# Reordering the fused two-layer kernel: banks of one norm exchanged in the scan stage, matmul passes, GpSimd and decay work reordered, one block of the first attention's values later

## What was changed

- First attention: the fifth block of the next chunk's values (the second part of the function at L338's line) is issued after the preceding window's sums and values, no longer before them; in chunk 0 three matmuls whose result nobody reads are put in its old place.
- Norm of the last chunk in the scan (LN7, chunk 3): its centred data goes to bank 1 and its variance to bank 0, the other way round than before. The second matmul of tick 92 waits for the variance to be read (the Ln), the first of tick 93 for the norm's end; the first matmul of tick 92 waits for neither.
- The ticks of steps 32 and 47 are issued before the step's broadcast matmuls, those of 11 and 20 join the ones issued right behind them, and the sums of states follow these ticks.
- GpSimd's work of step 31 waits for the input product of step 32.
- ScalarE's eviction of z and the first four decays of chunk 2 come in step 29, before the activations of step 30's ticks.

```diff
--- before.py
+++ after.py
@@ -417,10 +417,12 @@
                         a0_project_pe(t, c - 1, (0, 1))
                     if c > 0 and w == 4:
                         a0_project_pe(t, c - 1, (2, 3))
-                    if c + 1 < NCH and w == 4:
-                        a0_v_pe(t, c + 1, 1)
+                    if c == 0 and w == 4:
+                        unread_pe(t, 3, 6)
                 if n > 0:
                     a0_values_pe(t, n - 1)
+                if c + 1 < NCH and w == 4:
+                    a0_v_pe(t, c + 1, 1)
             a0_project_pe(t, NCH - 1, (0, 1, 2, 3))
 
         def a0_square_act(a, c):
@@ -1514,12 +1516,14 @@
                 if k < 4:
                     if k == 0:
                         t.wait_ge(ln_free, 1 + (late_count(LN5[c // 2], c % 2) if i < NCH else chunk_count(LN8[c])))
-                        if i == 4:
-                            t.wait_ge(ln_free, 1 + chunk_count(LN7[3]))
                     x = XN[:, chunk(c)]
+                    if g == 4 * F1_TICKS + 1:
+                        t.wait_ge(ln_free, 1 + chunk_count(LN7[3]))
                     ring_free(t, i, 2 * k)
                     t.matmul(PS[:, ring_bank(i, 2 * k), :], w1T[:, k * P:(k + 1) * P], x, start=True,
                              stop=True).then_inc(f1_gate, 1)
+                    if g == 4 * F1_TICKS:
+                        t.wait_ge(ln_log, chunk_root(LN7[3]))
                     ring_free(t, i, 2 * k + 1)
                     t.matmul(PS[:, ring_bank(i, 2 * k + 1), :], w2T[:, k * P:(k + 1) * P], x, start=True,
                              stop=True).then_inc(f1_gu, 1)
@@ -1718,8 +1722,6 @@
             if u + 1 < NU:
                 inputs_pe(t, u + 1)
             outputs_pe(t, u)
-            if u % 4 == 0 and u > 0:
-                states_pe(t, u // 4 - 1)
 
         def decay_act(a, u0):
 
@@ -1809,6 +1811,8 @@
         def step_pool(g, u):
 
             behind_scan(g, u)
+            if u == 2 * DS - 1:
+                g.wait_ge(m_dbx, u + 2)
             if u % 4 == 3:
                 pair_pool(g, u // 4, 0)
             elif u % 4 == 0 and u >= 4:
@@ -1917,7 +1921,7 @@
             return ticks_by(u) - (0 if u in IDLE_STEPS else 2 if u in DOUBLE_STEPS else 1), ticks_by(u)
 
         TAIL = ticks_by(NU - 1)
-        TICKS_LEAD = (7, 25, 36, 50)
+        TICKS_FIRST, TICKS_LEAD = (32, 47), (7, 11, 20, 25, 36, 50)
         assert ticks_by(19) == 3 * F1_TICKS and ticks_by(37) == 4 * F1_TICKS
         LN5_TICK = 16
 
@@ -1945,9 +1949,13 @@
             inputs_pe(t, 0)
 
             for u in range(NU):
+                if u in TICKS_FIRST:
+                    f1_pe(t, *ticks(u))
                 step_pe(t, u)
                 if u in TICKS_LEAD:
                     f1_pe(t, *ticks(u))
+                if u % 4 == 0 and u > 0:
+                    states_pe(t, u // 4 - 1)
                 if u == 1:
                     t.wait_ge(x_f1, 2)
                     chunk_center_pe(t, 1, 3, XR)
@@ -1996,11 +2004,11 @@
                     chunk_center_pe(t, 0, 3, XR)
                 if u == 41:
                     t.wait_ge(ln_free, 1 + chunk_count(LN6[3]))
-                    chunk_center_pe(t, 3, 0, XN)
+                    chunk_center_pe(t, 3, 1, XN)
                     t.wait_ge(x_m, 2)
                     chunk_var_pe(t, LN8[0], 0, 6)
                 if u == 42:
-                    chunk_var_pe(t, LN7[3], 3, 1)
+                    chunk_var_pe(t, LN7[3], 3, 0)
                 if u == 44:
                     m_project_pe(t, 3, 0, 2)
                 if u == 45:
@@ -2012,7 +2020,7 @@
                     chunk_center_pe(t, 1, 3, XR)
                 if u == 50:
                     chunk_var_pe(t, LN8[1], 1, 6)
-                if u not in TICKS_LEAD:
+                if u not in TICKS_FIRST and u not in TICKS_LEAD:
                     f1_pe(t, *ticks(u))
                 if u == 3 * DS - 1:
                     f1_pe(t, ticks_by(u), ticks_by(u) + PAUSE)
@@ -2107,7 +2115,6 @@
                 if u == 29:
                     m_x_silu_act(a, 2)
                     m_softplus_act(a, 2)
-                if u == 30:
                     m_evict_z_act(a, 2)
                     decay_act(a, 32)
                 if u == 32:
@@ -2121,10 +2128,10 @@
                 if u == 40:
                     chunk_square_act(a, LN8[0], 0, 3)
                 if u == 41:
-                    chunk_square_act(a, LN7[3], 3, 0)
+                    chunk_square_act(a, LN7[3], 3, 1)
                     chunk_root_act(a, LN8[0], 0, 6)
                 if u == 42:
-                    chunk_root_act(a, LN7[3], 3, 1)
+                    chunk_root_act(a, LN7[3], 3, 0)
                 if u == 44:
                     m_evict_xdt_act(a, 3)
                     m_z_silu_act(a, 2)
@@ -2207,7 +2214,7 @@
                 if u == 42:
                     chunk_scale_dve(v, LN8[0], 0, 3, XN)
                 if u == 43:
-                    chunk_affine_dve(v, LN7[3], 3, 0)
+                    chunk_affine_dve(v, LN7[3], 3, 1)
                 if u == 45:
                     m_conv_dve(v, 3)
                 if u == 46:
```

## The computation

```python
x = x + _L0_attn_a_ref(_layernorm(x), ...)   # dilated window attention, 16 heads, normalised q and k
x = x + _L0_ffn_ref(_layernorm(x), ...)
x = x + _L0_attn_b_ref(_layernorm(x), ...)   # gated linear scan
x = x + _L0_ffn_ref(_layernorm(x), ...)
x = x + _L1_attn_a_ref(_layernorm(x), ...)   # full attention with decay
x = x + _L1_ffn_ref(_layernorm(x), ...)      # silu(w1 x) * (w2 x), gelu(h1), gelu(h2), w3
x = x + _L1_attn_b_ref(_layernorm(x), ...)   # selective scan, 16 states
x = x + _L1_ffn_ref(_layernorm(x), ...)

# the selective scan, for each token
dA = jnp.exp(dt_t[..., None] * A)
hstate = dA * hstate + dt_t[..., None] * B_t[:, None, :] * x_t[..., None]
y_t = jnp.sum(hstate * C_t[:, None, :], axis=-1)
s_t = jnp.mean(hstate * jax.nn.sigmoid(sg_t)[:, None, :], axis=1)
```

## The kernel as it stood

| what | before |
|---|---|
| median of three runs | 1106.72 us |
| profiled execution, its own time | 1106.86 us |
| span of its profile | 1105.1 us |
| PE / DVE / ACT / POOL busy | 94% / 67% / 62% / 15% |
| PE busy in 870 to 900 us, 900 to 930 us, 930 to 960 us (30 us each) | 26.34, 24.41, 28.20 us |
| DVE busy in the same | 28.45, 25.26, 26.88 us |
| granted TensorE clock in 900 to 930 us, and in 930 to 960 us | 0.94, 1.00 |
| PE busy and granted clock in 30 to 60 us (first attention) | 25.29 us, 0.94 |
| two w1 matmul passes of a tick (L1521, x2) at the full clock | 1.02 us |

### Its profile

How to read it: one execution, slowest core, us unless ns; L and a number is a source line. 1 busy time by engine, 2 the same in 40 slices (tenths; PEclk the granted TensorE clock), 3 DMA queues, 4 the chain that set the end, 5 groups by cost and what they waited for, 6 DMA issues and landing times.

```text
span 1105.1 us, 16075 instructions
## 1 busy us (share of the span) xinstructions
PE 1039.6 (94%) x6100; PEld 419.5 (38%) x6100; DVE 740.2 (67%) x1196; ACT 683.6 (62%) x1144; POOL 169.8 (15%) x119
## 2 busy tenths in 40 slices
PE   9799999988999999999999999999999979999998
PEld 5233333335433333333333334443334323334443
DVE  2688327346999999999999721034899997971110
ACT  4787525346088888888888774357676855724331
POOL 0222631006000001000000000000333341440000
PEclk9999999999999999999999999999999999999999
DMA  8000000038870321303000000000000000000000
GB/s 274 1 1 1 0 1 0 0 125 239 264 135 3 66 43 26 64 4 65 8 4 7 9 1 1 0 1 0 1 0 1 1 0 1 1 10 1 9 10 9
DMA packets 30243, 38.37 MB, mean 35 GB/s; under 512 B 7004, under 2 KB 21340, under 8 KB 29784
## 3 DMA queue, kind: packets, MB, share of 16 engines
q1 hardware_dynamic: 30168, 37.36, 13.1%
HBM read 23.23 MB, written 13.86 MB: 34 GB/s over the span
## 4 chain that ended last, share of the span: by engine, by line
PE 60%; DVE 13%; ACT 7%; issue 2%; DVEq 0%; ACTq 0%
PE PS L1536 17%; PE PS L1059 10%; PE PS L1035 6%; DVE ffn L947 6%; ACT arena L1069 3%; PE PS L1521 2%; PE PS L1524 2%; PE PS L937 2%; PE PS L1547 2%; DVE PS L1084 2%; PE PS L1603 2%; PE PS L1101 1%; ACT arena L1075 1%; PE PS L1713 1%; PE PS L1002 1%
## 5 line engine op out<-in xcount | busy, mean ns | idle before, releaser
L1069 ACT ACTIVATE arena<-PS 128x384 f32<-128x384 f32 (+1 forms) x512 | 257.9, 547 | 81.5 <-PE PS L1035 68.9
L947 DVE CUSTOM_DVE_ANT_0 ffn<-PS,XP 128x1024 bf16<-128x1024 f32 x256 | 301.3, 1217 | 6.7 <-PE PS L937 5.0
L937 PE MATMUL PS<-arena 48*128 48x512 bf16 (+3 forms) x704 | 172.3, 323 | 5.6 <-DVE MX L947 5.5
L1035 PE MATMUL PS<-arena 50*128 50x512 bf16 (+3 forms) x640 | 169.2, 317 | 1.7 <-ACT arena L1069 1.7
L1059 PE MATMUL PS<-arena 128*32 128x256 f32 x2048 | 162.1, 392 | 1.4 <-ACT arena L1080 0.5
L1566 ACT ACTIVATE arena<-PS,w_scl 128x512 f32<-128x512 f32 x64 | 43.6, 687 | 125.8 <-PE PS L1536 125.6
L1536 PE MATMUL PS<-arena,w_h1T 128*128 128x512 f32 x256 | 115.4, 594 | 0.3 <-DVE arena L1575 0.3
L1536 PE MATMUL PS<-arena,w_h2T 128*128 128x512 f32 x256 | 115.0, 594 | 0.0
L1035 PEld LDWEIGHTS PS<-arena 50*128 50x128 bf16 x640 | 49.4, 93 | 101.6 <-ACT arena L1069 65.9
L1750 DVE TENSOR_TENSOR_SCAN arena<-arena 128x512 f32<-128x512 f32 x64 | 81.6, 1275 | 2.7 <-ACT arena L1734 2.5
L1536 PEld LDWEIGHTS PS<-arena,w_h1T 128*128 128x128 f32 x256 | 48.3, 190 | 59.4 <-issue 54.0
(11 more groups left out here) (233 smaller groups left out, 1575.7 us busy)
## 6 DMA issues: line engine op xcount, KB each, us to landing
arena<-scr SPq DMA_DIRECT2D x64, 192.0 KB, 5.4
scr<-arena SPq DMA_DIRECT2D x16, 384.0 KB, 4.6
scr<-arena SPq DMA_DIRECT2D x16, 256.0 KB, 4.2
scr<-arena SPq DMA_DIRECT2D x16, 128.0 KB, 3.0
XP<-xT SPq DMA_DIRECT2D x1, 1024.0 KB, 4.9
w_h1T<-h1T SPq DMA_DIRECT2D x1, 1024.0 KB, 7.2
w_h2T<-h2T SPq DMA_DIRECT2D x1, 1024.0 KB, 8.4
out_xT<-XR SPq DMA_DIRECT2D x4, 256.0 KB, 2.2
```

Of the source, the lines that this page charges most:

```text
L937: mm = t.matmul(PS[:, bank, k0 - lo:k1 - lo], packed(m, g, v, slice(q * P, (q + 1) * P), KP), packed(m, g, 2 + v, slice(k0, k1), KP), star ...
L947: v.tensor_tensor_reduce(JUNK[:, u % 2, :], PS[:, bank:bank + 2, :].rearrange("p a b -> p (a b)"), STRIP[:, at:at + S], 1.0, -3.0e38, ALU. ...
L1035: mm = t.matmul(PS[:, score_bank(T, i), at:at + b_ - a_], packed(n, g, 2 + v, slice(kt * P, (kt + 1) * P), KP + MROWS), packed(n, g, v, sl ...
L1069: nc.scalar.activation(PT[:, T % 2, score_head(T, i), a0_:a1_], PS[:, score_bank(T, i), a0_:a1_], ACT.Exp).then_inc(s_free, 1)
```

## Forecast, written ahead of the run

TensorE and VectorE were taken to alternate as the limit where the change acts. Terms 3.5 + 1.0 + 0.5 + 1.4 = 6.4 us, lowered to 5.2 us, gave 1101.5 us, range 1098.5 to 1104.8 us.

## Measured

Run time went down by 0.93%.

The kernel after takes 1096.43 us (median of four runs, 1096.09 to 1097.75) against 1106.58 us before (1104.39 to 1108.14): a ratio of 0.9907, 95% interval 0.9893 to 0.992, that is 10.2 us less by the medians. The profiled executions stand 9.1 us apart in their spans. The ratios here are estimated over the single runs and differ by up to 0.0006 from the quotient of the medians shown.

A forecast was written before the change was run, and what follows sets the result against it.

The forecast's parts named there:

- step 36: Scan, with step 32 and the earlier decays: forecast to give perhaps 0.5 us together.
- Tick 92: Last chunk's norm in the scan: exchanged banks return VectorE's 2.62 us idleness and about 0.9 us, 3.5 us.
- Step 47: Scan: the tick put ahead fills TensorE's 1.65 us idleness before the last chunk's broadcast, worth about 1 us.
- Chunk 2's start: Scan, steps 32 and 36 and the earlier decays: forecast to give perhaps 0.5 us.
- GpSimd's added wait: Scan, step 31: the reordering of GpSimd was forecast to be worth nothing visible.
- The first attention: At the 2.25 us gap for a copy of values: 0.7 us idleness and half of 1.5 us slow passes, about 1.4 us.
- The discount of 1.2 us: Whole kernel: the sum of 6.4 us was lowered to 5.2 us, as VectorE may take some back.
- The feared slower end: Steps 29 to 31: ScalarE frees ring banks late, TensorE stalls at step 30, about 1109.5 us; chance of slower 0.03.

## Afterwards

### Why the prediction was right in direction and wrong in size

Forecast were 1101.5 us, 5.2 us less, with a range of 1098.5 to 1104.8 us; measured were 1096.43 us, 10.2 us less. The direction was right, and so were the places named in the scan, but for step 36, which brought nothing. The main cause of the outcome is the exchange of banks at tick 92: alone it brought the kernel from 1106.12 to 1100.91 us (ratio 0.9954, 0.9939 to 0.9969), and 4.79 us between the scans of steps 43 and 46 in its profile; with all of the change but the exchange the kernel took 1102.67 us, 6.2 us over the kernel after.

- **Tick 92, forecast 3.5 us, measured 4.8 us.** This is the largest step of the forecast, and its price was too low. The mechanism was right: TensorE waited 3.94 us for the norm's end, VectorE then waited for TensorE. The term was mis-sized because VectorE's first wait (2.62 us) was taken whole and its second, 1.98 us at the next tick's product in the same profile, was lumped with the clock into "about 0.9 us". The two waits sum to 4.60 us, and 4.8 came back. With the gap filled by unread matmuls and the wait kept, VectorE's first wait fell from 2.62 to 1.01 us, the second stayed at 1.98 us, and 1.6 us came back: that is the clock's part in this profile, 3.2 us is the wait's.
- **Step 47, forecast 1.0 us, measured 1.7 us.** TensorE's whole gap of 1.65 us was worth its length; with that tick alone put back the kernel took 1098.08 us, 1.65 over the kernel after. The forecast cut it to 1 us because "VectorE is nearly full there", and that was the wrong reading: VectorE had 1.76 us of wait for ScalarE's decays before the scan of step 48 and 0.53 us for TensorE before that of step 51; the first fell to 0.60 us and the second to nothing.
- **Chunk 2's start (the ticks of steps 32 and 36 and the earlier decays), forecast 0.5 us, measured 1.0 us, and 0.5 us more that had no term.** 1.03 us lie between the scans of steps 31 and 33. Of these, 0.17 us are GpSimd's added wait, which was called worth nothing; without it the interval was 7.57 us, with it 7.40 us. Most of the rest is VectorE's wait of 0.76 us for ScalarE's decays, which is gone. Step 36 has no part in it: from the scan of step 33 to that of 43 both kernels take 34.11 us. The other 0.5 us lie between the scans of steps 0 and 31, where the ticks of steps 11 and 20 and the state sums were reordered; the forecast had no term for them, and none was tried apart.
- **The first attention, forecast 1.4 us, in the profiles 2.2 us at its end and 1.5 us once the second attention had begun.** 1.9 us come at the 2.25 us gap (a lead of 0.90 us before it, 2.78 us behind it) and 0.3 us at later windows; 0.7 us went again where the second attention now waits for a transfer. But about 1.6 us of it is slow clock that the kernel before doesn't always have: a kernel with the old order had the same 2.25 us gap, ran the eight passes behind it in 0.96 us and not in 1.72 us, and came out 1.6 us earlier. Against that profile the new order gained 0.3 us at the gap and 0.3 us at later windows, about what the transfer took back (0.5 to 0.8 us in four profiles). What it does bring is that the clock held there in all five profiles that have it, and in one of three with the old order. With that part alone the kernel took 1104.94 us against 1106.12 us, ratio 0.9994 (0.9982 to 1.0006), no gain that shows. As a step, it took one execution's clock for the kernel's.
- **The discount of 1.2 us "as VectorE may take some of it back"** was wrong. Between the scans of steps 33 and 43, where VectorE leaves TensorE waiting, both kernels take 34.11 us; in no later interval of the scan stage was more than 0.03 us given back.
- **The feared slower end**, ScalarE held at step 29 and the ring run dry, didn't come: from step 31 to 33 the kernel after is faster.

The places sum to 4.8 + 1.7 + 1.5 = 8.0 us in the scan. The rest of the 10.2 us is not shown place by place, but the granted clock of the single runs says what most of it is. Of 26 runs of the kernel before, seven at a mean granted clock of 0.997 took 1104.02 to 1104.49 us, seventeen at 0.994 or 0.995 took 1105.52 to 1106.90 us, and two at 0.992 took 1107.98 and 1108.31 us. Of the kernel after, three of four runs had 0.998 and took 1096.09 to 1096.46 us. Between the middle of these three and the middle of the seven lie 7.9 us, the scan's 8.0 us; so the other 2 us are, as an estimate from these runs, clock that the kernel before lost elsewhere in most of its runs. Where each run lost it isn't known, as one run of each kernel was profiled.

Two statements of the Trainium skill bear on chunk 2's start. "SBUF — State Buffer", section "SBUF: two separate sides", says that VectorE and GpSimd share a pair of ports under an exclusive lock: of a VectorE instruction with two SBUF inputs and a GpSimd instruction that reads SBUF, the one that starts first has the pair to its end, and the other blocks. The trace agrees: before, GpSimd's addition ran from 867.34 to 868.61 us, and VectorE's instruction that finishes chunk 2's step sizes, started at 867.52 us, took 1.63 us, where it takes 0.69 us alone. Holding GpSimd back moved the cost to the scan, which started 0.38 us behind the addition and took 1.97 us against 1.23. "ScalarE: Activation LUTs", section "What ACT_TABLE_LOAD costs", gives about 1283 ns for a load and 2.66 us for a whole switch with its drain. The load is 1.28 us here, but a switch cost no more than that. In the kernel before, an activation ended at 862.94 us, the load ran from 862.96 us, and the next activation began at 864.25 us. The measurement decides: by it the two loads saved are 2.6 us of ScalarE, and its busy time fell by 2.2 us in all.

### What to carry to other kernels

When an engine restarts late, add up every wait that it hands on, not only the first: list the waits of the engine that depends on it over the next few steps, and take their sum as the price. A gap in TensorE that program order makes (a lent bank, a broadcast whose input is late) is best mended by finding work that needs nothing of the late input; check for each bank when its last reader ends, and lend first the one that is free first. Slow passes after a gap are to be priced as a chance: look whether the same gap in other executions is followed by them (after 3.94 us in all three profiles, after 2.25 us in two of three), and sort the runs by their granted clock before comparing medians.

### What the runs showed of the hardware

The clock after one and the same gap differs from one profile to the next. After 2.25 us of idleness in the first attention eight passes took 1.72 us in two profiles and 0.96 us in a third. Against the third, the two came out of this place 1.6 and 2.7 us later, so the same gap cost nothing, 1.6 us or 2.7 us of clock. After the 3.94 us gap at tick 92 the granted clock was at its lower level (1.2 GHz) in each of the three profiles that have that gap unfilled: the tick's first two passes took 2.04 or 2.05 us, and 1.12 us where unread matmuls had filled the gap. The rows of the four passes that followed sum to 3.7 us before and 4.0 us with all of the change but the exchange, where two broadcasts and eight state sums were slow too, 1.2 us more in all.

The scan stage repeats to 0.01 or 0.02 us between executions where the clock doesn't fall: 14.44 to 14.45 us from scan 47 to 51 in the kernels with the old order there, 12.75 or 12.76 us with the new. Intervals between like instructions therefore resolve changes of 0.1 us that medians of runs that spread over 4 us can't show.
